# Scan stage of a four-layer image block: y finished one state later, residuals behind their scan, x normalised ahead, a ring of eight products

## What was changed

In VectorE's order of a step y of the step before is finished at state 4 instead of state 3, behind the drive of state 4. The residual of a state comes behind the scan of this state instead of ahead of it. ScalarE normalises x two steps ahead at state 13 instead of one step ahead at state 0. The fourth projection (B and C) goes out at state 4 instead of 5. TensorE spreads B for state 5 ahead of the addition of state 0. The ring of products has eight places instead of four, u has two buffers instead of four; the semaphores' starting values follow.

```diff
 BACKLOG = 4
-RING = 4
+RING = 8
@@
-        u = sb("u", [128, 4, ND, TS])
+        u = sb("u", [128, 2, ND, TS])
@@
-        ISSUE = (1, 2, 3, 5, 6, 7, 9, 11, 13, 15)
+        ISSUE = (1, 2, 3, 4, 6, 7, 9, 11, 13, 15)
@@ TensorE
             pe.wait_ge(consts, 16 * 9)
+            pe.sem_inc(y_done, RING - BACKLOG)
@@
+                        if n == BACKLOG:
+                            spread(i, j, n + 1)
                         add_state(i, *divmod(j * NST + n - BACKLOG, NST))
-                        if not pooled(n):
+                        if not pooled(n) and n != BACKLOG:
                             spread(i, *divmod(j * NST + n + 1 + pooled(n + 1), NST))
@@ ScalarE
-                    a_(u[:, j % 4, k, :], Pb[:, 0:TS], ACT.Identity, bias=vec[:, k, 0:1]).then_inc(p_kept, 1)
+                    a_(u[:, j % 2, k, :], Pb[:, 0:TS], ACT.Identity, bias=vec[:, k, 0:1]).then_inc(p_kept, 1)
@@
             middle_part(0, 0)
+            normalise(0, 1)
@@
-                        if n == 0:
-                            normalise(i, j + 1)
                         if n == 4:
                             softplus(i, j + 1)
                         if n == 8:
                             middle_part(i, j + 1)
+                        if n == 13:
+                            normalise(i, j + 2)
@@ VectorE
             def scan(i, j, n):
-                dve.wait_ge(hc_done, at(i, j, NST, n + 1))
+                dve.wait_ge(hc_done, at(i, j, NST, n + 1 + RING - 4))
@@
-                        if n == BACKLOG - 1:
+                        if n == BACKLOG:
                             finish_y(i, j - 1)
+                        scan(i, j, n)
                         if n in ISSUE[PREP:]:
                             residual(i, j - 1, ISSUE.index(n) - PREP)
-                        scan(i, j, n)
```

More of the change, by code:

```diff
@@ L1603, in times_u @@
                 pool.wait_ge(p_kept, at(i, j, PREP, PREP))
-                nc.gpsimd.tensor_tensor(du[:, j % 2], delta[:, j % 2], u[:, j % 4], ALU.mult).then_inc(delta_du, 1)
+                nc.gpsimd.tensor_tensor(du[:, j % 2], delta[:, j % 2], u[:, j % 2], ALU.mult).then_inc(delta_du, 1)
             def rest_b(i, j):
@@ L1687, in finish_y @@
                 for k in range(ND):
-                    v.scalar_tensor_tensor(ys[:, k, :], u[:, j % 4, k, :], vec[:, k, 3:4], Yb[k][:, 0:TS], ALU.mult, ALU.add).then_inc(ys_done, 1)
+                    v.scalar_tensor_tensor(ys[:, k, :], u[:, j % 2, k, :], vec[:, k, 3:4], Yb[k][:, 0:TS], ALU.mult, ALU.add).then_inc(ys_done, 1)
             def residual(i, j, k):
@@ L1712, in _ @@
             v.tensor_tensor(b_dt[:], vec[:, :, 1], vec[:, :, 2], ALU.add).then_inc(ready, 1)
-            v.memset(u[:, 3], 0.0).then_inc(ready, 1)
+            v.memset(u[:, 1], 0.0).then_inc(ready, 1)
             v.memset(xc[:, 3], 0.0).then_inc(ready, 1)
```

## What the kernel has to compute

```python
def _L2_conv_ref(x, W_proj, b_proj, A_log, D, dt_bias, W_out, b_out):
    seq = x.reshape(B, C, L).transpose(0, 2, 1)          # L = 3136, C = DIM = 192
    proj = seq @ W_proj.T + b_proj
    x_in = proj[..., :DIM]
    delta = proj[..., DIM:2 * DIM]
    Bm = proj[..., 2 * DIM:2 * DIM + D_STATE]            # D_STATE = 16
    Cm = proj[..., 2 * DIM + D_STATE:]
    A = -jnp.exp(A_log)
    delta = jax.nn.softplus(delta + dt_bias)
    # for every pixel t:  h = exp(delta_t * A) * h + (delta_t * x_t) * B_t
    #                     y_t = sum over the 16 states of h * C_t
    y = _selective_scan(x_in, delta, A, Bm, Cm, D)       # adds x_in * D
    out = y @ W_out.T + b_out
    return out.transpose(0, 2, 1).reshape(B, C, H, W)
...
x = x + _L2_conv_ref(_gn(x), ...)
```

## Where the time went without the edit

| | kernel before |
|---|---|
| median of 3 | 9994.01 us (9993.47 to 10000.96) |
| the profiled execution, its own time | 9994.31 us |
| its span in the profile | 9992.6 us |
| mean granted TensorE clock | 0.923 |
| TensorE matmuls, busy | 8306.1 us (83%) |
| VectorE, busy | 7459.1 us (75%) |
| GpSimd, busy | 5005.5 us (50%) |
| ScalarE, busy | 4684.6 us (47%) |

### One profiled run, no edit

One profiled execution on the slowest core, in us unless ns is written; L12 is line 12 of the kernel. 1 busy time (PEld: TensorE's weight loads), 2 busy tenths in 40 slices (PEclk: granted clock), 3 DMA queues, 4 the chain that ended last, 5 costly groups with the idle time before them and its releaser, 6 DMA issues. The chain is left out here.

```text
span 9992.6 us, 127174 instructions
## 1 busy us (share of the span) xinstructions
PE 8306.1 (83%) x37557; PEld 5054.1 (51%) x37557; DVE 7459.1 (75%) x8825; ACT 4684.6 (47%) x9720; POOL 5005.5 (50%) x1965
## 2 busy tenths in 40 slices
PE   7999999996666664888888888888888888889999
PEld 4666666665554552444444444444444444456666
DVE  3555555555999997999999999998999999933333
ACT  1222222224555553555555555555555555534444
POOL 0000000003766664788788787887878878800000
PEclk9999999998888886999999999999989999989999
DMA  5656666563232322222222222222222222234444
GB/s 138 156 143 151 151 146 156 142 151 71 63 82 68 77 77 72 69 72 77 70 70 77 69 73 74 72 76 68 73 76 71 71 75 71 71 108 124 125 119 116
DMA packets 333310, 952.60 MB, mean 95 GB/s; under 512 B 69200, under 2 KB 201200, under 8 KB 310896
## 3 DMA queue, kind: packets, MB, share of 16 engines
q1 hardware_dynamic: 310576, 789.77, 30.9%
q0 software_dynamic: 11264, 77.21, 3.3%
q10 hardware_dynamic: 10752, 77.10, 2.3%
HBM read 778.67 MB, written 165.21 MB: 94 GB/s over the span
## 5 line engine op out<-in xcount | busy, mean ns | idle before, releaser
L1643 POOL TENSOR_TENSOR l_hc<-l_h,l_crep 128x1176 f32<-128x1176 f32 x1024 | 2737.7, 2681 | 896.9 <-DVE l_h L1682 443.3
L433 PE MATMUL l_psum_conv<-l_hi,l_toep 112*128 112x432 f16 (+8 forms) x9600 | 2587.3, 332 | 10.5 <-issue 8.2
L1470 PE MATMUL l_psum_y<-l_hc,l_ident 128*128 128x392 f32 x6168 | 2232.5, 504 | 121.6 <-DVE l_y L1688 119.3
L1682 DVE TENSOR_TENSOR_SCAN l_h<-l_decay,l_state,l_psum_dub 128x392 f32<-128x392 f32 x2016 | 1930.1, 1013 | 22.0
L1470 PEld LDWEIGHTS l_psum_y<-l_hc,l_ident 128*128 128x128 f32 x6168 | 1207.9, 198 | 1040.8 <-issue 274.5
L433 PE MATMUL l_psum_conv<-l_lo,l_toep 112*128 112x416 f16 (+5 forms) x4800 | 1591.6, 332 | 0.0
L912 POOL TENSOR_TENSOR l_acc<-l_acc,l_prod 96x1568 f32<-96x1568 f32 x224 | 1014.3, 4530 | 535.7 <-ACT l_prod L1028 520.2
L1555 ACT ACTIVATE l_decay<-l_delta,l_aneg 128x392 f32<-128x392 f32 x2313 | 1261.4, 610 | 3.2 <-POOL l_delta L1599 2.5
L433 PEld LDWEIGHTS l_psum_conv<-l_hi,l_toep 112*128 112x128 f16 x9600 | 947.6, 99 | 612.8 <-issue 17.4
L1665 DVE TENSOR_TENSOR l_psum_dub<-l_du,l_psum_b 128x1176 f32<-128x1176 f32 x768 | 1064.5, 1386 | 75.8 <-POOL l_du L1604 36.8
L389 POOL DMA_DIRECT2D l_x<-in_x x32 | 16.5, 516 | 1984.4 <-DVEq L648 1929.8
(11 more groups left out here) (227 smaller groups left out, 12468.1 us busy)
## 6 DMA issues: line engine op xcount, KB each, us to landing
l_toep<-taps_l SPq DMA_DIRECT2D x384, 645.8 KB
l_crep<-bc_seq SPq DMA_DIRECT2D x1028, 196.0 KB, 3.4
l_toep<-taps_l SPq DMA_DIRECT2D x384, 173.2 KB
l_brep<-bc_seq SPq DMA_DIRECT2D x514, 98.0 KB, 3.2
l_x<-x SPq DMA_DIRECT2D x132, 294.0 KB, 4.7
x<-l_xo SPq DMA_DIRECT2D x130, 294.0 KB, 3.5
l_x<-in_x POOLq DMA_DIRECT2D x32, 1176.0 KB, 8.4
x<-l_out ACTq DMA_DIRECT2D x32, 1176.0 KB, 8.7
```

What stands on the lines that cost most here:

```text
L433: last = mm(CV[j][:, i0 * B:(i0 + n) * B], rows_[:, r * PITCH:r * PITCH + OUT], img[:, p, i0 + d:i0 + d + n, c * B:(c + 1) * B], start=(d ...
L1470: last = mm(Yb[k][:, 0:TS], ident[:], hc[:, n % RING, k, :], start=(n == 0), stop=(n == NST - 1))
L1643: nc.gpsimd.tensor_tensor(hc[:, n % RING], h[:, n % 4], crep[:, q % CRING, n % CN, :].unsqueeze(1).to_broadcast([128, ND, TS]), ALU.mult). ...
L1682: v.tensor_tensor_scan(h[:, n % 4, k, :], decay[:, nth(n) % 4, k, :], Db[:, k, 0:TS], start, ALU.mult, ALU.add).then_inc(h_done, 1)
```

## On the chip

Change in run time: -2.2%.

The changed kernel takes 9775.62 us (9766.29 to 9778.76, four executions), the kernel before 9993.74 us in the same comparison: 218 us less, ratio 0.978 with a 95% interval of 0.9763 to 0.9797. The prediction was 9795 us.

A forecast was written before the change was run, and what follows sets the result against it. VectorE was taken to set the scan stage's pace, its idle time being what could be won. 105 us before the residuals plus 90 us before y gave 195 us off 9994, about 9795 us, range 9700 to 9880.

The forecast's parts named there:

- The residuals behind their scan: Scan stage, VectorE: each residual issued behind its state's scan finds its projection done, winning 105 of about 110 us waited.
- y one state later: Scan stage, VectorE's 3.5 us a step before y: 1.3 to 1.5 won, 90 us; about 2 move before the fourth scan.
- The chain worked out from the trace of before: One scan-stage step after third projection's end P: fourth scan ends P + 3.5, drive four P + 4.9, y P + 6.6.
- Nothing was counted for the earlier projection, the earlier normalisation and the ring: Scan stage: earlier B and C projection, earlier normalisation and the ring keeping GpSimd running were given no gain.
- The sum, 195 us: Whole kernel: 105 us from the residuals plus 90 us from y, taking 9994 to about 9795 us.
- the forecast's two terms: VectorE's waits in the scan stage: 105 us won before the residuals and 90 us before y.
- The way to the other side: Four successive projections delay TensorE, pauses lower its clock; drives wait 3.5 us a step more for spreads: 10020 us; slower 0.04.

## Afterwards

### Why the prediction was right, and where a step of it missed

The main cause first. VectorE sets the pace of the scan stage. By the profiles the change took 335 us of waiting out of its order (225 us before y, 109 us before the residuals) and put 128 us in, ahead of the scans whose decays ScalarE leaves in PSUM (every fourth state). The net of 206 us is nearly all of the 218 us measured. It needs y's new place, the residuals' new place and the projection of B and C at state 4 together: with y and the residuals moved but that projection at state 5 the kernel took 10055 us, with the projection at state 4 but y and the residuals in their old places 10029 us, both more than the 9994 us of before.

**The residuals behind their scan: 105 us were forecast.** Of the wait of 116 us over the stage 7 us are left, behind the last step, and nothing inside the loop, as forecast. But it can't be called this part's own gain: with the residuals alone put back the kernel took 9830.7 us, 55 us more. The other parts had already shortened that wait from 1.7 to 0.7 us a step. The output projections, for which the residuals waited, took 642 ns a matmul before and 556 ns with only the residuals put back; that this is why the wait was shorter is not shown.

**y one state later: 90 us were forecast, 2 us a step left as a wait of the fourth scan.** Right in mechanism and near in size: the wait of the scans for their decays is 2.0 us a step (86.1 us in 42.4 steps, nearly all of it at the fourth scan), the old one before y was 3.5 us, so 1.5 us a step or 96 us. The chain worked out from the trace of before (second part of the scan at P + 1.6, scan over at P + 3.5, drive at P + 4.9, y at P + 6.6, with P the end of the third projection) was met within 0.1 us. With y (and the spread for state 5 with it) put back alone the kernel took 9837.5 us, 62 us more. The reason for the remaining wait was tested: ScalarE works in order, and two decay tiles of the fourth scan stood behind its wait for a projection. With these two put ahead, the wait fell from 86.1 to 6.6 us in 3000 us and the kernel took 9651.5 us. The Trainium skill, "TensorE: Matmul & The Clock Gate", Part 1, on the engine queue depths, calls ScalarE's queue strictly first in, first out. The trace agrees: the two decays ran at once behind the kept projection (from P + 1.0), and VectorE waited 1.39 us for them.

**Nothing was counted for the earlier projection, the earlier normalisation and the ring.** For the ring and the normalisation this is right: with both undone the kernel took 9770.9 us. For the projection of B and C, issued one state earlier, it is the step that missed, and by more than the whole gain: with it alone back at state 5 the kernel took 10054.9 us, 279 us more. The prediction took each wait as a separate account and left TensorE's work at state 4 out. In the new order TensorE waits there for a drive and then for y. Without a projection to do it stood for 2.96 and 1.25 us in the step shown, and the granted clock, 1.00 ahead of it, was 0.57 over the next 7 us. The addition behind y took 4.29 us instead of 2.21, and VectorE waited 2.7 us for the spread of a later drive. That the pause and its clock make most of it, and not the lateness of the projection, was shown by filling the pause with a projection whose result nobody uses: the clock stayed at 1.00, the addition took 2.21 us, and the kernel took 9833.2 us although the real projection was still late. So 222 of the 279 us came with the pause and its clock, and the other 57.6 us stayed with the projection's late place: they stand as a wait for decays, in the step shown 1.34 us at the eighth scan.

The Trainium skill, "TensorE: Matmul & The Clock Gate", Part 1, says that "the default state is throttled, and activity releases the throttle". The trace agrees: the same addition takes 4.29 us behind the pause and 2.21 us with the pause filled.

**The sum, 195 us, was right to 23 us partly by luck.** Waits read in one order of the program add up only for that order. Four orders were timed, as one table:

| | y and residuals in their old places | in their new places |
|---|---|---|
| fourth projection at state 5 | 9994 us (the kernel before) | 10055 us |
| fourth projection at state 4 | 10029 us | 9776 us |

The upper left is the kernel before, with the old ring and normalisation; that these give nothing was shown only in the right column. Moving y and the residuals alone loses 61 us, moving the projection alone (with the new ring and normalisation) 35 us; together they win 218 us. That the forecast's two terms, taken from the old order, still came near is luck in so far as the projection, for which nothing was counted, was moved as well.

**The way to the other side** was four projections in successive states, after which TensorE's pauses lower its clock, with 10020 us. In the changed kernel it did not happen: the mean granted clock of the stretch rose from 0.92 to 0.95. With y and the residuals put back, at 10029 us, the pauses and the lower clock came (TensorE stood 2.01 us at state 5, and the projections of u took 585 ns a matmul instead of 493), but what waited was the eighth scan, for its decays (41.2 us in 3000), and not the drives for their spread (7.2 us). Drives that wait for their spread, 2.4 us a step, were measured in the opposite arrangement, with only three projections in successive states and none at state 4.

### What to carry to other kernels

Moving a wait of the engine that sets the pace wins what is left between the old wait and the next one that stands in its way, and here that could be read ahead of time from one step of the timeline: write down the chain from the event that is late. Look at the same time at what TensorE does in the new gap, since a pause of a few microseconds can double the time of the work behind it (4.29 us instead of 2.21 for one addition here); a piece of work that it has to do anyway belongs there. Parts of such a change have to be timed together, as one of them alone can lose what both win.

### What the runs showed of the hardware

In the step shown TensorE had been busy for 9.77 of 10 us at a granted clock of 1.00. Then it stood for 2.96 us, ran a single spread of 0.34 us and stood for 1.25 us, and the granted clock of the next 7 us was 0.57: nearly all of them at 1.2 GHz and not at 2.4 GHz. With a pause of 1.11 us in place of the one of 2.96 us the clock stayed at 1.00. Filling the pause in each of the 64 steps was worth 222 us, 2.3% of the kernel, and with the projection at state 5 the program that computes it twice was faster than the one that computes it once.
